# One VectorE maximum instead of two for attention score tiles up to 384 columns wide

### Which function is being tuned?

```python
scores = jnp.einsum('bqhd,bkhd->bhqk', xq, xk) * scale
scores = jnp.where(causal[None, None], scores, NEG_INF)
probs = jax.nn.softmax(scores.astype(jnp.float32), axis=-1)
out = jnp.einsum('bhqk,bkhd->bqhd', probs, xv)
...
x = x + 0.5 * _L0_ffn_ref(_layernorm(x), ...)
x = x + _L0_attn_ref(_layernorm(x), ...)
x = x + 0.5 * _L0_ffn_ref(_layernorm(x), ...)
```

### What does the change do?

Where an event's two tiles are at most 384 columns wide and lie in neighbouring banks (the second number is the first plus one; a pair that goes round the end of the ring is not), one reduction reads both banks and writes the maxima of both. It waits for both tiles' matmuls and frees both banks with one increment of two at its end. All other events keep two reductions.

```diff
                     if UNITS[u][0] == "turnmax":
                         split(u)
                     else:
-                        for x in range(2):
-                            reduce(u, x)
+                        (a, b), wide = BANK_OF["unit", u], len(UNITS[u][4]) * UNITS[u][6]
+                        if b == a + 1 and wide <= 3 * P:
+                            reduce_both(u)
+                        else:
+                            for x in range(2):
+                                reduce(u, x)
+
+                def reduce_both(u):
+                    _, q, i, half, ps_, _, width = UNITS[u]
+                    dve.wait_ge(sc_ok, u + 2)
+                    to = mx[0][:, 0:4 * HQ] if i < HQ else by_half[half][:, :]
+                    to = to.rearrange("p (x h i) -> p x h i", x=2, h=2)[:, :, ps_[0]:ps_[0] + len(ps_), i % HQ]
+                    a = BANK_OF["unit", u][0]
+                    scores = banks[:, a:a + 2, 0:len(ps_) * width].rearrange("p x (h w) -> p x h w", w=width)
+                    nc.vector.tensor_reduce(to, scores, AX.X, ALU.max).then_inc(mx_ok, 2)
```

### What did one profiled run look like?

The page is one execution under the profiler, slowest core; times in us unless marked ns, Lnnn a source line. Parts: engine busy times, 40 slices in busy tenths (PEclk is TensorE's granted clock), DMA queues, the critical chain, the costliest instruction groups (busy, mean ns, idle before and its releaser), DMA issues.

```text
span 1425.2 us, 23330 instructions
## 1 busy us (share of the span) xinstructions
PE 1395.2 (98%) x9260; PEld 999.1 (70%) x9260; DVE 806.6 (57%) x1424; ACT 514.1 (36%) x749; POOL 415.5 (29%) x490
## 2 busy tenths in 40 slices
PE   7999999999999999999999999999999999999999
PEld 6778888878888777454554554544687888888887
DVE  6775445543433576688998998884442232444222
ACT  4542221121111111577777767677321111111110
POOL 3541113763221444533223323231221131121111
PEclk9999999999999999799999999989999999999999
DMA  8347988787465876643243355332056676645653
GB/s 291 156 172 259 349 327 309 258 279 251 177 236 206 235 270 216 176 113 93 73 112 90 79 139 125 71 85 70 15 220 223 237 259 242 245 183 189 240 201 124
DMA packets 78155, 270.66 MB, mean 190 GB/s; under 512 B 14624, under 2 KB 26592, under 8 KB 56544
## 3 DMA queue, kind: packets, MB, share of 16 engines
q1 hardware_dynamic: 58272, 225.90, 45.6%
q0 software_dynamic: 9984, 25.44, 7.1%
q10 hardware_dynamic: 9792, 17.83, 3.8%
HBM read 204.11 MB, written 64.49 MB: 188 GB/s over the span
## 4 chain that ended last, share of the span: by engine, by line
PE 89%; DVE 5%; DMA 2%; ACT 1%; issue 1%; POOL 1%; ACTq 0%; SPq 0%; DVEq 0%; POOLq 0%
PE fb L1457 43%; PE fb L1527 16%; PE po L1660 10%; PE fb L1616 7%; PE fb L1642 7%; PE fb L1579 3%; DVE max_half L1237 2%; PE fb L1502 1%; DMA slot<-slots_scratch 1%; PE fb L1601 1%; ACT probs L1397 1%; PE fb L1495 0%; PE fb L1480 0%; DMA packed<-in_w 0%; DMA qs<-ml 0%
## 5 line engine op out<-in xcount | busy, mean ns | idle before, releaser
L1457 PE MATMUL fb<-xh,slot 128*128 128x512 f32 (+1 forms) x1664 | 529.3, 393 | 5.5 <-issue 2.3
L1457 PEld LDWEIGHTS fb<-xh,slot 128*128 128x128 f32 (+1 forms) x1664 | 309.0, 186 | 75.6 <-issue 3.1
L1457 PE MATMUL fb<-xl,slot 128*128 128x512 f32 (+1 forms) x832 | 324.1, 389 | 0.0
L1397 ACT ACTIVATE probs<-fb 128x1024 f32<-128x1024 f32 (+1 forms) x276 | 253.3, 940 | 108.2 <-PE fb L1579 66.1
L1237 DVE TENSOR_REDUCE max_half<-fb 128x1 f32<-128x512 f32 (+2 forms) x448 | 261.2, 642 | 37.2 <-PE fb L1616 26.6
L1004 POOL TENSOR_TENSOR gs<-gb,gs 128x512 fp32r<-128x512 f32 (+1 forms) x88 | 113.6, 1291 | 524.4 <-ACT gs L1352 524.4
L1527 PE MATMUL fb<-slot,gs 128*128 128x512 f32 (+1 forms) x1020 | 243.3, 394 | 1.8 <-DVE slot L1151 1.8
L1527 PEld LDWEIGHTS fb<-slot,gs 128*128 128x128 f32 (+1 forms) x1020 | 188.6, 188 | 45.5 <-issue 4.4
L1327 ACT ACTIVATE th<-fb 128x512 f32<-128x512 f32 (+1 forms) x88 | 52.5, 596 | 414.4 <-PE fb L1457 408.6
L1457 PEld LDWEIGHTS fb<-xl,slot 128*128 128x128 f32 (+1 forms) x832 | 154.7, 186 | 33.0
L1156 DVE SCALAR_TENSOR_TENSOR ub<-th,fb 128x512 f32<-128x512 f32 (+1 forms) x88 | 60.4, 687 | 199.1 <-ACT th L1327 199.1
(11 more groups left out here) (94 smaller groups left out, 1271.3 us busy)
## 6 DMA issues: line engine op xcount, KB each, us to landing
slot<-slots_scratch SPq DMA_DIRECT2D x141, 1024.0 KB, 5.9
slots_scratch<-slot SPq DMA_DIRECT2D x17, 1024.0 KB, 3.9
slots_scratch<-stage SPq DMA_DIRECT2D x8, 1024.0 KB, 10.5
o_scratch<-osb POOLq DMA_DIRECT2D x32, 256.0 KB, 3.7
ks<-kh_scratch SPq DMA_DIRECT2D x44, 128.0 KB, 5.5
qs<-qh_scratch POOLq DMA_DIRECT2D x88, 64.0 KB, 2.6
v_scratch<-va SPq DMA_DIRECT2D x16, 272.0 KB, 2.9
vq<-v_scratch POOLq DMA_DIRECT2D x16, 272.0 KB, 8.0
```

Source lines behind the costliest of these rows:

```text
L1397: nc.scalar.activation(pr[g % 2][:, 2 * pair:2 * pair + 2, 0:width], banks[:, a:a + 2, 0:width], ACT.Exp, scale=SCALE).then_inc(ex_ok, 1)
L1457: last = nc.tensor.matmul(bank, w, x, start=i == 0, stop=i == len(pairs) - 1)
```

### How long did it take before?

| what | before |
|---|---|
| median of 3 runs | 1428.64 us (1424.49 to 1431.35) |
| profiled execution: own time; span | 1426.98 us; 1425.2 us |
| PE busy | 1395.2 us (98%) |
| VectorE (DVE) busy | 806.6 us (57%) |
| ScalarE (ACT) busy | 514.1 us (36%) |
| chain that ended last | PE 89%, DVE 5%, DMA 2% |
| maxima into `max_half` (L1237) | x448, 261.2 us |
| maxima into `rowmax` (L1237) | x192, 103.6 us |

### What was predicted before the run?

The prediction took PE to bound the kernel in the attention stage, with VectorE close behind. It subtracted 1.5 us of gain from 1428.6 us, counted nothing for later bank release, and forecast about 1427 us, range 1420 to 1433 us.

### Faster or slower?

Slower: a run takes 1.4% more time than it did.

The change made the kernel slower: 1448.36 us (1446.34 to 1453.26) against 1429.59 us, median of four runs of each, ratio 1.0142, 95% interval 1.0105 to 1.0179. That is 18.8 us by the medians, and 15 to 26 us by the interval.

What follows compares the result with a forecast made beforehand.

Steps and rivals of the forecast that it cites:

- the later release: Ring of banks: first bank comes free about 0.4 us later, next user several matmuls away, so nothing was counted.
- the 7.9% of maxima in the chain: Attention stage chain: maxima lie on 7.9%, so shorter VectorE could give something back where PE waits for a bank.
- 59.85 of 60 us busy: Attention stage: PE, busy 59.85 of 60 us, bounds the kernel; VectorE is close behind at 53.33.
- the 0.09 us worked out before: VectorE maxima: about 0.09 us for each instruction, from the pitch of 512- and 384-column reductions.
- 7 us at most: VectorE: some 82 reductions vanish at 0.09 us each, about 7 us of its time at most.
- the 1.5 us that the prediction counted as gain: VectorE in the attention stage: most saving is off the path; a fifth of 7 us counted, 1.5 us.
- this rival: Ring of banks: later release costs up to 82 x 0.1 us, giving 1436 us; slower by over 0.5%: chance 0.12.

### Why was the prediction wrong?

**The main cause.** The change keeps the first bank of an event occupied until the end of the joint reduction, and PE soon needs just that bank. An event is a pair of score tiles that VectorE reduces to row maxima; seven banks go round as a ring, and a step of the stage takes eight. A reduction of one 384-column tile took 0.55 us and then freed its bank; the joint one takes 0.95 us and frees both banks only then. Where the event is the last that PE issues in a step, as for 50 of the 83 merged events, its first bank goes to the second tile of the next step's second score pair. PE takes its matmuls in the order of the program, and that tile started 0.3 to 0.5 us later in these 50 places: 19.4 us worked out from the starts of the matmuls, 18.8 us measured by the medians (15 to 26 us by the interval). With two separate reductions but both banks freed at the end of the second, the kernel was as slow (ratio 1.0143); with only those 50 events merged it was as slow too (1.0147), and with only the 33 others merged it kept its time (1.0002).

**The step that failed** was to count nothing for the later release, the term that turned out to be the whole loss of 18.8 us. The prediction saw that the first bank comes free about 0.4 us later, and set it aside because the ring's next user is "several matmuls away". Several matmuls is a distance, not a slack. The slack was to be had from the trace of the kernel before: from the start of an event's matmuls (700.46 us) to the start of the second score pair (701.39) PE had 0.93 us of work, while the first tile's maxima began at 701.01 and took 0.55 us, up to 701.56. So at this 384-column event the bank was already 0.17 us late, and any later release had to be paid in full. With separate reductions whose first one merely waited for both tiles, and so began 0.07 us later, PE's second tile moved back by 0.07 us behind the 384-column events: there was no slack at all at this width.

**A row of the chain that said so was misread.** The prediction took the 7.9% of maxima in the chain before as a small possible gain, and as a matter of the 512-column tiles, which the change leaves alone. In order of time the chain before (700 us is inside the stage; L1616 makes an event's tiles, L1642 the score pairs, L1660 the product with the values) reads:

```profile
697.85 0.47 PE fb L1616 x2
698.32 0.69 DVE max_half L1237
699.01 0.04 issue
699.06 0.49 PE fb L1642
699.55 0.98 PE po L1660 x8
```

An event's matmuls, one reduction of the first tile, then one score matmul alone: the second tile, waiting for the bank of the event's first tile. A 512-column reduction of 0.69 us was already too long for this loop. At 384 columns, with 0.55 us, the second tile lagged by 0.24 us or less (medians), and around 701 us the chain did not pass through the maxima. The joint reduction of 0.95 us puts the narrow tiles on the chain as well. Behind a merged 384-column event the chain after reads (L1629 makes the event, L1592 adds its mask, L1655 makes the score pairs):

```profile
705.39 0.37 PE fb L1629 x2
705.76 0.12 PE fb L1592 x4
705.88 0.03 issue
705.91 0.02 DVEq L1237
705.93 0.04 issue
705.98 0.97 DVE max_half L1242
706.95 0.04 issue
706.99 0.50 PE fb L1655
```

**PE's busy share hid it.** The prediction took 59.85 of 60 us busy as proof that PE has work at hand. But while one tile of a score pair waits for its bank, the other runs, so most of such a wait is no idle time. Before, too, the second tile stood 0.37 us (median) behind the first in one of the steps that follow a 512-column event, while PE was shown as busy. After the change PE was still shown 58.83 of 60 us busy, while it issued 645 matmuls instead of 685. In the whole execution the score matmuls, each as long as before, kept PE busy 13.4 us longer because they overlapped less, and only 6.5 us showed as idle time before them. The starts of the two tiles told the loss, the busy share did not.

**What was right.** The gain on VectorE is small, as forecast: 0.065 us for a merge of two 384-column tiles, against the 0.09 us worked out before, and 3.6 us less busy time in all, against 7 us at most. It is off the path: with only the 33 harmless merges the time did not move (ratio 1.0002, 0.9977 to 1.0026). So the 1.5 us that the prediction counted as gain, a fifth of 7 us with no row behind the fifth, did not show; it was too small to decide anything. The prediction also named the cost that decided, later release of first banks, as the way to a slower kernel, at 82 x 0.1 = 8 us and 1436 us (the sum gives 1437). That was outside its own range of 1420 to 1433 us. The number of costly merges was lower, 50, but each cost 0.3 to 0.5 us, so even this rival's cost was too small by more than a factor of two.

**Sizes that follow from the reductions.** At 256 columns the joint reduction takes 0.28 us longer than the first single one (0.69 against 0.41), and the second tile moved by 0.28 and 0.26 us. At 384 columns it takes 0.40 us longer (0.95 against 0.55) and starts 0.10 us later behind the event's first matmul (0.65 us against 0.55, medians of the traces). That makes 0.50 us, and the tile moved by 0.51 and 0.50. Of the 0.10 us, the wait for both tiles alone, with separate reductions, gave 0.07; where the rest comes from was not followed up.

### What carries over to other kernels?

Merging two instructions that each release a buffer delays the first release; before that is done, find in the ring who takes that buffer next and read from the trace how long the engine takes to get there, not how many instructions lie between. An instruction off the path by its busy time can still lie in a loop of buffer, producer and consumer, and the sign of it is a single item of a usually paired issue behind a wait. Here merging is harmless only for events whose first bank has a long way to its next user, and there it gains nothing measurable, because VectorE waits for PE's next tile anyway. No run gave the ring more slack, so what merging is worth with an eighth bank, say, is not shown.

### What did the runs show of the hardware?

The two tiles of a pair, which use different halves of PE's rows, normally share their time: two matmuls of 512 columns were done in 0.48 us together (705.67), while one alone took 0.47 us (706.24) and its late partner 0.50 us (706.99). So PE spends a second full matmul's time when the partner's bank comes free only after the first has ended; with a lag of 0.24 us both were done in 0.73 us. The Trainium skill, "TensorE: Matmul & The Clock Gate", Part 3: Packing small matmuls, says that small matmuls placed on different tiles of the array can run at the same time; the trace agrees, with these numbers, as long as both may start.

Also: reading two banks by one VectorE instruction has no cost that shows. Two joint reductions of 768 columns took 1.82 us against 1.95 us for four of 384.
